# Silu by a hyperbolic tangent between the exponentials, and inverse roots on VectorE, in a differential attention layer

### What does this kernel compute?

```python
def _L0_attn_ref(x, Wq, Wk, Wv, Wo, ...):            # x: 4 x 4096 x 1024, 16 heads of 2 x 32
    ...
    probs = softmax(einsum('bhqd,bhkd->bhqk', q, k))
    w = probs[:, :, 0] - lam * probs[:, :, 1]
    attn = jnp.einsum('bhqk,bhkd->bhqd', w, v)
    rms = jax.lax.rsqrt(jnp.mean(attn * attn, axis=-1, keepdims=True) + EPS)
    attn = attn * rms * subln_g * (1.0 - LAMBDA_INIT)
    return attn @ Wo

def _L0_ffn_ref(tokens, gate_w, w0, b0, w1, b1):
    ...
    e0 = jax.nn.silu(x @ w0.T + b0)
    e1 = jax.nn.silu(x @ w1.T + b1)
    out = e0 * fw[:, 0:1] * m0 + e1 * fw[:, 1:2] * m1

x = x + _L0_attn_ref(_layernorm(x), ...)
x = x + _L0_ffn_ref(_layernorm(x), ...)
```

### What was edited?

Silu(z) is computed as (z/2)(1 + tanh(z/2)): ScalarE writes tanh(z/2) to a buffer of the second normalization that is free by then, one tile at a time in slots of their own; VectorE multiplies (1 + tanh) by z in place (`mix`), and the half goes into the gate factors. The inverse roots of the units but the last, and of the second normalization of chunks 0 to 2, become a first guess from the bits of the number and three Newton steps on VectorE. The last unit's root stays on ScalarE, after a small Ln ahead of its wait, and a small Tanh stands ahead of the last chunk's gate.

```diff
-ROOT_STEPS = (22, 25)
+ROOT_STEP = 20
+ROOT_BITS = float(0x5F3759DF)
...
+    def tanh_of(c, e, t):
+
+        return h2[t % 2] if c < 3 or t < 2 else h2f[t % 2]
...
+        def inverse_root(y, x, a):
+
+            step(ve.tensor_scalar(y.bitcast(I32), x.bitcast(I32), -0.5, ROOT_BITS, op0=ALU.mult,
+                                  op1=ALU.add))
+            for _ in range(3):
+                step(ve.scalar_tensor_tensor(a, y, -0.5, y, op0=ALU.mult, op1=ALU.mult))
+                step(ve.tensor_tensor(a, a, x, op=ALU.mult))
+                step(ve.scalar_tensor_tensor(y, a, 1.5, y, op0=ALU.add, op1=ALU.mult))
...
-            ve.tensor_scalar(zm[:, :], zm[:, :], 1.0 / 64, float(EPS), op0=ALU.mult, op1=ALU.add
-                             ).then_inc(s_cu, 1)
+            i = ve.tensor_scalar(zm[:, :], zm[:, :], 1.0 / 64, float(EPS), op0=ALU.mult, op1=ALU.add)
+            if u < NU - 1:
+                step(i)
+            else:
+                i.then_inc(s_cu, 1)
 
         def finish_unit(u):
-            ve.wait_ge(s_cr, u + 1)
+            if u == NU - 1:
+                ve.wait_ge(s_cr, 1)
...
-                ve.tensor_scalar(rst[:, 0:4], mv[:, 0:8].rearrange("p (t k) -> p t k", k=2)[:, :, 1],
-                                 float(EPS), None, op0=ALU.add).then_inc(s_v2, 1)
+                step(ve.tensor_scalar(rst[:, 0:4], mv[:, 0:8].rearrange("p (t k) -> p t k", k=2)[:, :, 1],
+                                      float(EPS), None, op0=ALU.add))
+                inverse_root(rst[:, 4:8], rst[:, 0:4], rst[:, 8:12])
 
         def normalize2(c, t):
-            ve.wait_ge(s_r2, c + 1)
...
-            ve.tensor_tensor(gs[:, 32:36], gs[:, 4:8], gs[:, 24:28], op=ALU.mult)
+            ve.scalar_tensor_tensor(gs[:, 32:36], gs[:, 4:8], 0.5, gs[:, 24:28], op0=ALU.mult,
+                                    op1=ALU.mult)
             step(ve.tensor_tensor(gs[:, 28:32], gs[:, 12:16], gs[:, 40:44], op=ALU.mult))
-            step(ve.tensor_tensor(gs[:, 36:40], gs[:, 28:32], gs[:, 24:28], op=ALU.mult))
+            step(ve.scalar_tensor_tensor(gs[:, 36:40], gs[:, 28:32], 0.5, gs[:, 24:28], op0=ALU.mult,
+                                         op1=ALU.mult))
+
+        def mix(c, e, t):
+            ve.wait_ge(s_sil, 8 * c + 4 * e + t + 1)
+            step(ve.scalar_tensor_tensor(zb[t][:, :], tanh_of(c, e, t)[:, :], 1.0, zb[t][:, :],
+                                         op0=ALU.add, op1=ALU.mult))
 
         def add_expert(c, e, t):
-            ve.wait_ge(s_sil, 8 * c + 4 * e + t + 1)
...
+            if s in (17, 19, 21, 23):
+                mix(c, 0, (s - 17) // 2)
             if s == 18:
                 gate_factors(c)
-            if s in (23, 32):
-                for t in range(4):
-                    add_expert(c, (s - 23) // 9, t)
+                add_expert(c, 0, 0)
+            if s in (19, 21, 23):
+                add_expert(c, 0, (s - 17) // 2)
+            if s in (26, 28, 30, 32):
+                mix(c, 1, (s - 26) // 2)
+                add_expert(c, 1, (s - 26) // 2)
...
+            if ls == ROOT_STEP and 1 <= u < NU:
+                inverse_root(zi[:, :], zm[:, :], zl[:, :])
...
+            step(ve.scalar_tensor_tensor(zb[t][:, f], tanh_of(3, 1, t)[:, f], 1.0, zb[t][:, f],
+                                         op0=ALU.add, op1=ALU.mult))
...
-                add_expert(3, 0, 0)
-                add_expert(3, 0, 1)
+                for t in range(2):
+                    mix(3, 0, t)
+                    add_expert(3, 0, t)
             if label[0] == "e" and label[2] == 1:
                 t, h = label[3], label[4]
                 if h == 0 and t >= 1:
                     add_half(t - 1, 1)
                 if h == 1:
                     if t < 2:
+                        mix(3, 0, t + 2)
                         add_expert(3, 0, t + 2)
...
-        def root_log(u):
-            sc.wait_ge(s_cu, u + 1)
+        def last_root():
+
+            sc.activation(lamr[0:8, 6:7], ones8[:, 0:1], AF.Ln)
+            sc.wait_ge(s_cu, 1)
             sc.activation(zl[:, :], zm[:, :], AF.Ln).then_inc(s_cl, 1)
-
-        def inverse_root(u):
-            sc.wait_ge(s_cl, u + 1)
+            sc.wait_ge(s_cl, 1)
             sc.activation(zi[:, :], zl[:, :], AF.Exp, scale=-0.5).then_inc(s_cr, 1)
-        def rstd2(c):
-            sc.wait_ge(s_v2, c + 1)
-            sc.activation(rst[:, 8:12], rst[:, 0:4], AF.Ln).then_inc(s_l2, 1)
-            sc.wait_ge(s_l2, c + 1)
-            sc.activation(rst[:, 4:8], rst[:, 8:12], AF.Exp, scale=-0.5).then_inc(s_r2, 1)
...
-        def silu(c, e, t):
+        def tanh_half(c, e, t):
             sc.wait_ge(s_pe, USE[("e", c, e, t, 1)] + 1)
-            sc.activation(zb[t][:, :], zb[t][:, :], AF.Silu).then_inc(s_sil, 1)
+            if c == 3:
+                sc.wait_ge(s_h2t, 32)
+            elif e == 0 and t < 2:
+                sc.wait_ge(s_pu, USE[("t", c, t + 2, 1)] + 1)
+            else:
+                sc.wait_ge(s_y, 8 * c + 4 * e + t - 1)
+            sc.activation(tanh_of(c, e, t)[:, :], zb[t][:, :], AF.Tanh, scale=0.5).then_inc(s_sil, 1)
 
         def between(c, s):
-            if s == 8:
-                rstd2(c)
             if s == 16:
                 gate_exp(c)
-            if s in (23, 32):
-                for t in range(4):
-                    silu(c, (s - 23) // 9, t)
+            if s in (17, 19, 21, 23):
+                tanh_half(c, 0, (s - 17) // 2)
+            if s in (26, 28, 30, 32):
+                tanh_half(c, 1, (s - 26) // 2)
...
-            if ls == ROOT_STEPS[0] and u >= 1:
-                root_log(u - 1)
-            if ls == ROOT_STEPS[1] and u >= 1:
-                inverse_root(u - 1)
...
-        def silu_half(t, h):
+        def tanh_last(t, h):
+            f = slice(h * 512, h * 512 + 512)
             sc.wait_ge(s_pe, USE[("e", 3, 1, t, h)] + 1)
-            sc.activation(zb[t][:, h * 512:h * 512 + 512], zb[t][:, h * 512:h * 512 + 512], AF.Silu
-                          ).then_inc(s_sil, 1)
-
+            sc.wait_ge(s_y, (25, 26, 27, 30)[t])
+            sc.activation(tanh_of(3, 1, t)[:, f], zb[t][:, f], AF.Tanh, scale=0.5).then_inc(s_sil, 1)
+
+        last_root()
         for t in range(4):
             normalize_last(t)
             keep_last(t)
+        sc.activation(lamr[0:8, 7:8], ones8[:, 0:1], AF.Tanh)
         gate_exp(3)
         for t in range(4):
-            silu(3, 0, t)
+            tanh_half(3, 0, t)
         for t in range(4):
             for h in range(2):
-                silu_half(t, h)
+                tanh_last(t, h)
 
     def gpsimd_program(gp):
         def load_weight(kind, q):
```

More of the change, by code:

```diff
@@ L9 @@
 BF16 = mybir.dt.bfloat16
+I32 = mybir.dt.int32
 AF = mybir.ActivationFunctionType
@@ L1010, in turn_squares, with mean_square @@
             step(ve.transpose(zt[:, :], xs[:, :]))
-        def mean_square():
+        def mean_square(u):
             step(ve.reduce_sum(zp[:, :], zt.rearrange("p (b r) -> p b r", r=32)[:, :, :], axis=AX.X))
@@ L1167, in vector_program @@
                 turn_squares(u - 1)
-                mean_square()
+                mean_square(u - 1)
+            if ls == ROOT_STEP and 1 <= u < NU:
+                inverse_root(zi[:, :], zm[:, :], zl[:, :])
             if ls == 40 and u < NU:
@@ L1315, in normalize_last @@
         def normalize_last(t):
-            sc.wait_ge(s_v2, 3 + t + 1)
+            sc.wait_ge(s_v2, t + 1)
             sc.activation(rst[:, 8 + t:9 + t], rst[:, t:t + 1], AF.Ln).then_inc(s_l2, 1)
@@ L1319, in normalize_last @@
                           ).then_inc(s_nm, 1)
-            sc.wait_ge(s_l2, 3 + t + 1)
+            sc.wait_ge(s_l2, t + 1)
             sc.activation(rst[:, 4 + t:5 + t], rst[:, 8 + t:9 + t], AF.Exp, scale=-0.5
                           ).then_inc(s_r2, 1)
-            sc.wait_ge(s_r2, 3 + t + 1)
+            sc.wait_ge(s_r2, t + 1)
             sc.wait_ge(s_nm, 2 * t + 1)
@@ L1328, in normalize_last @@
             if t < 2:
-                sc.wait_ge(s_pu, USE[("t", 2, t + 2, 1)] + 1)
+                sc.wait_ge(s_y, 20 + t + 3)
             else:
```

### What did one profiled run look like?

One profiled execution on the slowest core, in us unless ns is written; L12 is line 12 of the kernel. 1 busy time (PEld: TensorE's weight loads), 2 busy tenths in 40 slices (PEclk: granted clock), 3 DMA queues, 4 the chain that ended last, 5 costly groups with the idle time before them and its releaser, 6 DMA issues.

```text
span 2230.5 us, 64401 instructions; the slowest of 8 cores (2214.1 to 2230.5 us)
## 1 busy us (share of the span) xinstructions
PE 1990.6 (89%) x23498; PEld 819.8 (37%) x23728; DVE 874.7 (39%) x1847; ACT 2067.5 (93%) x2342; POOL 452.5 (20%) x510
## 2 busy tenths in 40 slices
PE   4868999999999999999888889998899898998977
PEld 2542333443334433344333333433234333342334
DVE  5742344333443344443222224334343323433345
ACT  4538999999999999999999999999999999999964
POOL 5862443114541144431100000100000000000000
PEclk9877999999999999999999999999999999999998
DMA  9533112011112121222562132112411113211021
GB/s 248 169 93 50 42 38 49 23 47 47 45 33 44 34 52 28 63 63 63 97 122 44 44 100 44 24 34 63 119 38 39 44 32 119 45 44 44 3 94 38
DMA packets 59401, 137.46 MB, mean 62 GB/s; under 512 B 13008, under 2 KB 33776, under 8 KB 52960
## 3 DMA queue, kind: packets, MB, share of 16 engines
q1 hardware_dynamic: 32160, 88.30, 16.1%
q0 software_dynamic: 26944, 45.04, 8.6%
HBM read 112.41 MB, written 33.46 MB: 65 GB/s over the span
## 4 chain that ended last, share of the span: by engine, by line
ACT 50%; PE 31%; issue 11%; POOL 3%; DVE 3%; DMA 2%; ACTq 1%; SPq 0%; DVEq 0%; POOLq 0%
ACT pt L1304 48%; PE psS L697 10%; PE psX L713 6%; PE psZ L730 4%; PE psP L639 3%; PE psP L631 1%; PE psP L743 1%; PE psP L768 1%; PE psP L780 1%; DMA xb<-x 1%; ACT zb L1283 1%; DMA wk_s<-wk 1%; PE pn L780 1%; POOL Est L1383 1%; POOL Ost L1384 0%
## 5 line engine op out<-in xcount | busy, mean ns | idle before, releaser
L1304 ACT ACTIVATE pt<-psS 128x1024 bf16<-128x1024 f32 x2048 | 1922.3, 1034 | 39.7 <-PE psS L697 31.8
L697 PE MATMUL psS<-Qb,Kb 64*64 64x512 bf16 x8192 | 842.6, 398 | 133.9 <-ACT pt L1304 105.7
L713 PE MATMUL psX<-pt,Vb 64*64 64x512 bf16 x4096 | 603.8, 381 | 0.3 <-ACT pt L1304 0.2
L713 PE MATMUL psY<-pt,Vb 64*64 64x512 bf16 x4096 | 597.2, 381 | 0.2 <-issue 0.2
L697 PEld LDWEIGHTS psS<-Qb,Kb 64*64 64x64 bf16 x8192 | 267.5, 104 | 841.3 <-issue 820.2
L730 PE MATMUL psZ<-pt,ones_s 128*32 128x512 bf16 x4096 | 319.3, 389 | 0.5 <-ACT pt L1304 0.5
L713 PEld LDWEIGHTS psX<-pt,Vb 64*64 64x64 bf16 x4096 | 246.0, 106 | 95.1 <-issue 10.1
L713 PEld LDWEIGHTS psY<-pt,Vb 64*64 64x64 bf16 x4096 | 224.1, 106 | 0.6 <-issue 0.6
L1427 POOL DMA_DIRECT2D attn_s<-anbuf x31 | 17.3, 559 | 758.2 <-DVE anbuf L1031 693.2
L1383 POOL TENSOR_TENSOR Est<-tec,tos 128x512 bf16<-128x512 f32 x48 | 62.9, 1311 | 325.2 <-DVE toc L910 324.1
L639 PE MATMUL psP<-hT,wk_s 128*128 128x512 bf16 x355 | 110.2, 408 | 16.8 <-issue 10.7
(11 more groups left out here) (200 smaller groups left out, 1701.6 us busy)
## 6 DMA issues: line engine op xcount, KB each, us to landing
Kb<-K_s SPq DMA_DIRECT2D x192, 128.0 KB, 4.2
Vb<-V_s SPq DMA_DIRECT2D x24, 1024.0 KB, 6.1
xb<-x SPq DMA_DIRECT2D x32, 512.0 KB, 5.3
V_s<-vst POOLq DMA_DIRECT2D x64, 128.0 KB, 2.3
x<-x SPq DMA_DIRECT2D x16, 512.0 KB, 8.0
out<-zb POOLq DMA_DIRECT2D x12, 512.0 KB, 11.1
K_s<-Est POOLq DMA_DIRECT2D x32, 128.0 KB, 2.2
K_s<-Ost POOLq DMA_DIRECT2D x32, 128.0 KB, 2.2
```

The lines of the kernel that those rows point to most:

```text
L697: mm = te.matmul(psS[kh * 64:kh * 64 + 64, p * 1024 + hd * 512:p * 1024 + hd * 512 + 512], Kb[ks % 3][r:r + 64, k0:k0 + 64], Qb[u % 3][m][ ...
L713: mm = te.matmul(bank[hd * 64:hd * 64 + 64, :], Vb[vs % 2][r:r + 64, j * 128 + hd * 64:j * 128 + hd * 64 + 64], pt[r:r + 64, p0 + hd * 512 ...
L1304: sc.activation(pt[:, r * 1024:r * 1024 + 1024], psS[:, p * 1024:p * 1024 + 1024], AF.Exp, scale=SCALE).then_inc(s_se, 1)
```

### How long did it take before?

| what | value |
|---|---|
| median of three runs | 2223.82 us (2222.15 to 2331.7) |
| the profiled execution | 2232.03 us, its span 2230.5 us on core 6 |
| spans of the eight cores | 2214.1 to 2230.5 us |
| busy | ScalarE 2067.5 us (93%), TensorE 1990.6 (89%), VectorE 874.7 (39%), GpSimd 452.5 (20%) |
| chain that ended last | ScalarE 50%, TensorE 31%, issue 11%, VectorE 3% |
| ScalarE's exponentials of the scores | 167.0 us to the last batch's end at 2158 us |
| stretch 690 to 750 us (projections beside) | TensorE 59.27, VectorE 20.59, ScalarE 59.71 us busy |
| stretch 1170 to 1230 us (no side work) | TensorE 48.59, VectorE 14.32, ScalarE 59.98 us busy |
| stretch 1830 to 1890 us (experts beside) | TensorE 49.86, VectorE 24.05, ScalarE 58.99 us busy |

### What was expected?

The prediction took ScalarE to set the attention loop's pace and VectorE to end the kernel. Its terms, -30 - 4 + 2 + 12 = -20 us, gave 2204 us, with 2189 to 2222 expected in 8 of 10 cases.

### What happened to the run time?

Slower: a run takes 2.2% more time than it did.

The changed kernel took 2271.23 us (2269.26 to 2275.15 in four runs) against 2223.82 us; the ratio is 1.0218 (95% interval 1.0201 to 1.0235), some 47 us slower. Its profiled execution took 2270.14 us, the slowest core's span is 2268.6 us. The forecast was 20 us faster. In some executions the cores of one die show a lower granted clock and the time is some per cent longer (2331.7 us in one of the kernel before); ratios and their intervals leave those executions out, while the medians given for a kernel are over all its runs.

What follows compares the result with a forecast made beforehand.

Steps and rivals of the forecast that it cites:

- The step that failed: Loop, VectorE: a Newton root of ten operations near 0.2 us, some 3 us per 60 us unit, fits; 2 us taken back.
- The roots' worth on ScalarE: ScalarE: 31 inverse-root pairs of 250 + 222 ns leave, saving 14.6 us; three for the second normalization, about 1.3 us.
- the premise that whatever leaves ScalarE shortens the loop: Attention loop: ScalarE sets the pace with 59.7 to 60.0 us of work in 60 us stretches; TensorE 48.6 to 59.3.
- The table loads: ScalarE in the loop: twelve loads become one if Tanh and Exp share a table, saving 11 x 1.283 = 14.1 us.
- The refilling: Loop: exponentials idled 31.8 us for scores; tiles one by one instead of four should save some 4 us.
- The end: After the loop, VectorE back to back from 2212 us: four full operations, eight halves and waits add 12 us.
- The other side that was named: Loop: Tanh's table lacks Exp, 24 tiles cost two loads each, 61.6 us instead of 15.4; 2266 us; slower by over 2%: 0.04.

### Why was the prediction wrong?

**The main cause.** The kernel became some 47 us slower because the Newton root, ten small dependent operations, was put into VectorE's queue directly ahead of the eviction of the only PSUM bank for side work, at the moment when GpSimd squares the rotated keys and queries. GpSimd held two of these operations (2.52 and 1.17 us instead of 0.18), the root took 6.0 us instead of 2.7, TensorE waited 3.8 to 4.3 us for the bank at eight places (32.4 us), restarted at a lower granted clock (a mean of 0.62 to 0.81 over a stretch of 5 us behind each stop), and ScalarE's exponentials, which set the loop's pace, idled 47.2 us in the projection units where they had idled 2.9. With the root moved seven steps later in the queue, behind the eviction and clear of GpSimd's squares, and nothing else altered, the kernel took 2223.2 us. With GpSimd's squares left out and the root in its bad place it took 2234.6 us, so GpSimd's hold makes some four fifths of it, and the place by itself the rest.

**The step that failed** is the sentence that a root of some 3 us lies "between two evictions" and that VectorE "has room", with 2 us taken back. It read room from the engine's busy share (39% over the span) and priced an operation by its mean of 200 ns. What mattered was the time left up to one eviction, and what an operation takes while GpSimd is busy. The time left stood in the trace of before: in this place VectorE idled only 2.11 us between the operation that the root now follows and the eviction.

```profile
861.46 1.50 DVE L1016 TENSOR_TENSOR zm<-zp 32x16 f32<-32x16 f32 x4
863.07 0.17 DVE L1018 TENSOR_SCALAR zm<-zm 128x16 f32<-128x16 f32 x1
865.36 0.69 DVE L906 TENSOR_TENSOR tec<-psP,cos_s 128x512 f32<-128x512 f32 x1 [2.11 <-PE psP L639]
```

So even a root of 2.7 us, near the 3 us forecast, was too long there: with GpSimd's squares left out TensorE still waited 0.4 to 1.1 us at each of the eight places. The hold by GpSimd had a sign too: the four 32 x 16 sums of the mean square, just ahead of the place, took 1.50 us there beside GpSimd's work and 0.98 behind the loop. In units 1 to 14 the kernel lost 46.8 us where 2 us had been allowed for this step, more than the whole forecast gain.

**The roots' worth on ScalarE was over-sized.** The sum took 250 + 222 ns for each of 31 pairs, 14.6 us. In units without side work the time from one logarithm to the next was 59.13 to 59.22 us before; after, 204 exponentials in a row start 0.9218 us apart, 59.0 us for 64. A pair was worth about 0.17 us there. Beside the projections no gain can be seen: units 1 to 14 took 843.6 us before, 843.5 with all roots on VectorE in the better place, and 843.2 with the changed kernel's early roots put back on ScalarE. So the premise that whatever leaves ScalarE shortens the loop was not borne out in these units; TensorE was busy for 59.27 of 60 us in a stretch of them before, which fits, but no run shows that it sets the pace there. Seventeen pairs lie elsewhere, by estimate some 3 us in all. An operation of 0.2 us mostly overlaps its neighbours: exponentials of 1.03 us start every 0.92 us. (The Trainium skill, "ScalarE: Activation LUTs", "What ACT_TABLE_LOAD costs", states that successive ACTIVATEs overlap by about 93 ns; the trace shows some 0.11 us for the exponentials.)

**The table loads were sized right.** A batch of four Silus with its two loads held up the exponentials for 6.5 us (1502.67 to 1509.19 us); a single tanh between them costs 0.95 us, 3.8 for four. Six times 2.7, less one load, is 15 us, against 14.1 forecast, and Tanh and Exp did share a table.

**The refilling went the other way.** Tiles one by one were to save 4 us of the exponentials' 31.8 us of idle time for scores, of which only 14.9 lay between 175 and 2130 us. From 1110 to 2130 us that idle time rose from 12.0 to 24.2 us, and stood at 21.1 with the root moved. One reason can be seen: the root of the second normalization and that of the unit stood in VectorE's queue one behind the other, and TensorE waited 3.9 us for the normalized tile. The rest was not taken apart.

**The end was right.** Four full products and eight halves were to add 12 us where VectorE runs back to back; the stretch grew by 10.5 us, and with the last chunk's Silu back on ScalarE it was 12.5 us shorter on the four cores that can be compared.

**The other side that was named**, a table for Tanh without Exp and two loads for each tile, did not happen; the true way to slower was not among those named. Even with the root well placed the change gains nothing: the loop falls by 15.9 us, about half of what was forecast for it and all of it behind the projections, the end gives 12 back, and the kernel takes 2223.2 us, the same as before.

### What carries over to other kernels?

When work is moved to an engine with room, don't read the room from its busy share: find the next thing in that engine's queue that another engine waits for, and count the time up to it with the operations at their longest in that stretch, not at their mean. A small operation that leaves a pacing engine is worth the change in the spacing of its neighbours, not its own duration, and where TensorE was nearly full no gain from it could be seen here. And a chain that needn't be early should stand behind the eviction: one number in the order of the queue was worth 48 us here.

### What did the runs show of the hardware?

- VectorE's operations on 128 x 16 elements, 0.17 to 0.18 us alone, were held up to 2.55 us while GpSimd ran tensor operations; the two looked at ended 0.03 us behind GpSimd's; with three of GpSimd's operations gone the mean of the root's first operation fell from 707 to 176 ns.
- Eight stops of TensorE of 3.8 to 4.3 us were each followed by a stretch of 5 us with a mean granted clock of 0.62 to 0.81; at the one looked at ScalarE idled 5.4 us for a stop of 3.9.
- A small activation between two exponentials cost ScalarE 0.09 us, though its record shows 0.2 to 0.3: before, the exponentials on both sides of one started 1.01 us apart, where 0.92 us is usual.
